# Turning the softmax matrix P of a block-sparse attention with VectorE and SBUF-to-SBUF transfers, values five units late

## The edit

TensorE no longer transposes P. VectorE transposes the 32x32 blocks of `Pn` into `Pb` (new, one buffer for two units), and for every two units SyncE issues sixteen transfers from SBUF to SBUF (32 partitions of 768 bytes each), which move the blocks to the partitions where they belong, into a wider `PTs`. The copy from PSUM on VectorE goes, bank R3 becomes a fourth projection bank, and the value matmuls of a unit follow five units after its scores rather than three; their moving operand is now read as four pieces of 32 columns, 384 elements apart. For row tile 0 the unseen key tile of `Pn` is set to zero.

```diff
@@ -29,6 +29,7 @@
 PAIRS = 8
 KEPT = 10
 ROWS_LAST = 13
+LAG = 5
 XSLOT_A = [0, 1, 2, 3, 4, 5, 6, 7, 0, 1, 2, 3, 4, 5, 7, 0, 1]
 NEG = -1.0e30
 
@@ -254,7 +255,7 @@
     events = {}
     slot = [0]
     marks["banks"] = list(bank["last"])
-    bank["of"] = 3
+    bank["of"] = 4
     bank["at"] = 0
     units = [0]
     at_u = []
@@ -269,21 +270,20 @@
         units[0] += 1
         at_u.append((pr, t))
         late = events.setdefault(k, [])
-        if u >= 3:
-            late.append(lambda: go(("values", u - 3, *at_u[u - 3])))
+        if u >= LAG:
+            late.append(lambda: go(("values", u - LAG, *at_u[u - LAG])))
         late.append(lambda: go(("scores", u, pr, t)))
-        if u >= 2:
-            late.append(lambda: go(("turn", u - 2, *at_u[u - 2])))
         events.setdefault(k + 1, []).append(lambda: go(("exp", u, pr, t)))
         events.setdefault(k + 3, []).append(lambda: go(("norm", u, pr, t)))
+        if u % 2:
+            events.setdefault(k + 3, []).append(lambda: go(("swap", u // 2)))
         return k
 
     def end_units(k):
-        u = units[0] - 1
-        for late, kind, v in ((2, "values", u - 2), (4, "turn", u - 1), (6, "values", u - 1),
-                              (6, "turn", u), (8, "values", u)):
+        u = units[0] - LAG
+        for i, late in enumerate((2, 3, 4, 6, 7)):
             events.setdefault(k + late, []).append(
-                lambda kind=kind, v=v: go((kind, v, *at_u[v])))
+                lambda v=u + i: go(("values", v, *at_u[v])))
 
     xc_free = deque([(0, "proj", PAIRS - 1, 3), (1, "proj", PAIRS - 1, 4),
                      (2, "proj", PAIRS - 1, 4)])
@@ -378,7 +378,6 @@
     xc_free.append((7, "wo", NQ - 1, 3))
 
     bank["of"] = 5
-    bank["last"][3] = ("dve_pt", units[0] - 1)
     bank["last"][4] = ("dve_o", units[0] - 1)
 
     def load_x2(t):
@@ -474,8 +473,9 @@
     xn2T = [at(f"xn2T{g}", xoff[g], 16 * 128 * GROUPS[g][1], BF16) for g in range(NG)]
     Praw = [at(f"Praw{s}", 68 * K + 3072 * s, 768, F32) for s in range(2)]
     Pn = [at(f"Pn{s}", 74 * K + 1536 * s, 768, BF16) for s in range(2)]
-    PTs = [at(f"PTs{s}", 77 * K + 1536 * s, 768, BF16) for s in range(2)]
+    Pb = [at(f"Pb{s}", o, 1536, BF16) for s, o in enumerate((77 * K, 87 * K))]
     ost = [at(f"ost{s}", 80 * K + 1536 * s, 768, BF16) for s in range(3)]
+    PTs = [at(f"PTs{s}", 90 * K + 3072 * s, 1536, BF16) for s in range(2)]
     slab = [120 * K, 96 * K]
     wS = {(n, s): at(f"w{n}S{s}", slab[s] + 8 * K * j, 4096, BF16)
           for j, n in enumerate("kqv") for s in range(2)}
@@ -523,7 +523,6 @@
     p45 = psum("p45", 1024)
     p67 = psum("p67", 1024)
     pT = p67.bitcast(BF16)
-    pPT = R4[3].bitcast(BF16)
     pS = [p67, p45]
     LG = 512
 
@@ -615,6 +614,16 @@
                     s = xslot[("a", t)]
                     e.dma_start(x1d[t * 128:(t + 1) * 128, :], Xa[s][:, :]).then_inc(
                         *S(f"x1_stored{s}").mark(t, 16))
+            elif kind == "swap":
+                v = st[1]
+                sp.wait_ge(S("dve_pb"), 2 * v + 1)
+                if v >= 2:
+                    sp.wait_ge(S("pe_o"), 2 * v - 3)
+                for q in range(4):
+                    for a in range(4):
+                        ins = e.dma_start(view(PTs[v % 2], a * 384, (1, 384), p0=32 * q, p=32),
+                                          view(Pb[v % 2], q * 384, (1, 384), p0=32 * a, p=32))
+                        ins.then_inc(*S(f"p_turned{v % 2}").mark(v, 16))
             elif kind == "values":
                 _, u, pr, t = st
                 g = GROUP_OF[t]
@@ -898,37 +907,24 @@
                                    Qb[s][:, h * NQ * 128 + t * 128: h * NQ * 128 + (t + 1) * 128],
                                    Kb[s][:, key: key + w], start=True, stop=True)
                 ins.then_inc(*S("pe_s").mark(u))
-            elif kind == "turn":
-                _, u, pr, t = st
-                b = u % 2
-                j0, c0, w = unit(t)
-                pe.wait_ge(S("dve_pn"), (u, 1))
-                if u:
-                    pe.wait_ge(S("dve_pt"), u - 1)
-                else:
-                    pe.wait_ge(S(marks["banks"][3][0]), marks["banks"][3][1])
-                for h in range(2):
-                    for j in range(j0, 3):
-                        o = h * 384 + j * 128
-                        ins = e.transpose(pPT[:, o:o + 128], Pn[b][:, o:o + 128], idb[:, :])
-                ins.then_inc(*S("pe_pt").mark(u))
             elif kind == "values":
                 _, u, pr, t = st
                 s = pr % 2
-                b = u % 2
+                b = u // 2 % 2
                 j0, c0, w = unit(t)
                 g = GROUP_OF[t + 1]
-                pe.wait_ge(S("dve_pt"), u)
-                pe.wait_ge(S("act_p"), (min(u + 1, n_units - 1), 1))
+                pe.wait_ge(S(f"p_turned{b}"), u // 2)
+                pe.wait_ge(S("act_p"), (min(u + LAG - 2, n_units - 1), 1))
                 if u >= 2:
                     pe.wait_ge(S("dve_o"), u - 2)
                 pe.wait_ge(S("act_kv"), ("v", pr, g, GROUPS[g][1] - 1))
                 for h in range(2):
                     for j in range(j0, 3):
                         o = (t - 1 + j) * 256 + h * 128
-                        ins = e.matmul(pS[(u + 1) % 2][:, h * 512 + 384:(h + 1) * 512],
+                        ins = e.matmul(pS[(u + LAG) % 2][:, h * 512 + 384:(h + 1) * 512],
                                        Vb[s][:, o:o + 128],
-                                       PTs[b][:, (h * 3 + j) * 128:(h * 3 + j + 1) * 128],
+                                       view(PTs[b], (u % 2) * 192 + (h * 3 + j) * 32,
+                                            (384, 4), (1, 32)),
                                        start=(j == j0), stop=(j == 2))
                 ins.then_inc(*S("pe_o").mark(u))
             elif kind == "wo":
@@ -1049,37 +1045,35 @@
                 a = att[u % 4]
                 dve.wait_ge(S("act_p"), (u, 1))
                 e.reciprocal(a[:, 4:6], a[:, 2:4]).then_inc(*S("dve_rs").mark(u))
+                if u >= 2:
+                    dve.wait_ge(S("dve_pb"), u - 2)
+                if t == 0:
+                    e.memset(view(Pn[b], 0, (384, 2), (1, 128)), 0.0).then_inc(
+                        *S("dve_rs").mark((u, "none")))
                 dve.own(S("dve_rs"))
-                if u >= 2:
-                    dve.wait_ge(S("pe_pt"), u - 2)
                 for h in range(2):
                     e.tensor_scalar_mul(Pn[b][:, h * 384 + c0:(h + 1) * 384],
                                         Praw[b][:, h * 384 + c0:(h + 1) * 384],
                                         a[:, 4 + h:5 + h]).then_inc(*S("dve_pn").mark((u, h)))
-            elif kind == "turn":
-                _, u, pr, t = st
-                b = u % 2
-                j0, c0, w = unit(t)
-                dve.wait_ge(S("pe_pt"), u)
-                if u >= 2:
-                    dve.wait_ge(S("pe_o"), u - 2)
-                if j0:
-                    out, src = (view(x, 128, (384, 2), (1, 256)) for x in (PTs[b], pPT))
-                else:
-                    out, src = PTs[b][:, :], pPT[:, 0:768]
-                e.tensor_copy(out, src).then_inc(*S("dve_pt").mark(u))
+                v = u // 2
+                dve.own(S("dve_pn"))
+                if v >= 2:
+                    dve.wait_ge(S(f"p_turned{v % 2}"), v - 2)
+                e.transpose(view(Pb[v % 2], (u % 2) * 192, (384, 4), (32, 6), (1, 32)),
+                            view(Pn[b], 0, (32, 4), (128, 6), (1, 32))).then_inc(
+                    *S("dve_pb").mark(u))
             elif kind == "values":
                 _, u, pr, t = st
                 g = GROUP_OF[t]
                 a, n = QGROUPS[g]
                 q = ost_of[(pr, g)]
                 dve.wait_ge(S("pe_o"), u)
-                if u + 3 < n_units:
-                    dve.wait_ge(S("pe_s"), u + 3)
+                if u + LAG < n_units:
+                    dve.wait_ge(S("pe_s"), u + LAG)
                 if q >= 3:
                     dve.wait_ge(S(f"o_stored{q % 3}"), ((q - 3) // NG, (q - 3) % NG))
                 e.tensor_copy(view(ost[q % 3], (t - a) * 128, (n * 128, 2), (1, 128)),
-                              view(pS[(u + 1) % 2], 384, (512, 2), (1, 128))).then_inc(
+                              view(pS[(u + LAG) % 2], 384, (512, 2), (1, 128))).then_inc(
                     *S("dve_o").mark(u))
             elif kind == "wo":
                 _, t, cg, i, before = st
```

## What the kernel has to compute

```python
def attn(x, Wq, Wk, Wv, Wo):           # 16 heads of 128
    q, k, v = split_heads(x @ Wq), split_heads(x @ Wk), split_heads(x @ Wv)
    # mask: 0 where |block(i) - block(j)| <= 2 (blocks of 64 rows), else -1e30
    scores = einsum('bhsd,bhtd->bhst', q, k) * 128 ** -0.5 + mask
    P = softmax(scores, axis=-1)
    out = einsum('bhst,bhtd->bhsd', P, v)
    return merge_heads(out) @ Wo
x = x + 0.5 * ffn(layernorm(x))
x = x + attn(layernorm(x), Wq, Wk, Wv, Wo)
x = x + 0.5 * ffn(layernorm(x))
```

## The kernel as it stood

| of the profiled execution (slowest core, core 5) | value |
|---|---|
| its own time | 1889.33 us |
| its span | 1887.8 us (cores 1880.3 to 1887.8) |
| TensorE busy (PE) | 1817.1 us, 96% |
| VectorE busy (DVE) | 776.7 us, 41% |
| ScalarE busy (ACT) | 541.7 us, 29% |
| TensorE's share of the chain that ended last | 91% |
| granted TensorE clock, mean over the span | 0.985 |
| software queue q0, hardware queue q1, share of 16 DMA engines | 32.8%, 10.0% |
| store od<-ost of 192 KB, SyncE, from issue to landing | 4.7 us median |
| DVE reduce for the maximum, mean | 941 ns |
| DVE scaling to `Pn`, one head, mean | 415 ns |
| DVE cast to `ost`, mean | 424 ns |

### One profiled run, no edit

The page is one execution under the profiler, slowest core; times in us unless marked ns, Lnnn a source line. Parts: engine busy times, 40 slices in busy tenths (PEclk is TensorE's granted clock), DMA queues, the critical chain, the costliest instruction groups (busy, mean ns, idle before and its releaser), DMA issues.

```text
span 1887.8 us, 35199 instructions; the slowest of 8 cores (1880.3 to 1887.8 us)
## 1 busy us (share of the span) xinstructions
PE 1817.1 (96%) x13748; PEld 1207.7 (64%) x13748; DVE 776.7 (41%) x1767; ACT 541.7 (29%) x1259; POOL 78.0 (4%) x96
## 2 busy tenths in 40 slices
PE   3889799999999999999999999999999999999998
PEld 2654456655777777777777777876444455655576
DVE  3125554652544453544454444445212432242331
ACT  1222333332433333333333333332000121332331
POOL 2000000000000000000000000010100000000000
PEclk7999899999999999999999999999999999999999
DMA  9932521329806060422406060397595292133012
GB/s 200 170 79 100 179 80 67 146 89 175 171 15 79 9 80 11 56 33 33 56 11 79 13 79 9 58 157 252 170 242 186 42 181 86 49 135 112 26 50 82
DMA packets 130817, 181.64 MB, mean 96 GB/s; under 512 B 3680, under 2 KB 116384, under 8 KB 120032
## 3 DMA queue, kind: packets, MB, share of 16 engines
q0 software_dynamic: 90048, 112.24, 32.8%
q1 hardware_dynamic: 40176, 67.12, 10.0%
q10 hardware_dynamic: 432, 0.05, 0.0%
HBM read 178.37 MB, written 59.77 MB: 126 GB/s over the span
## 4 chain that ended last, share of the span: by engine, by line
PE 91%; DMA 4%; DVE 1%; ACT 1%; issue 1%; POOL 0%; DVEq 0%; ACTq 0%; POOLq 0%; SPq 0%
PE R L876 24%; PE R L801 19%; PE R L871 13%; PE R L943 10%; PE R L851 5%; PE p L801 5%; PE R L832 4%; DMA Ob<-od 2%; PE p L929 2%; PE R L913 2%; PE p L783 2%; PE p L897 2%; DMA W2b<-w2p 1%; PE p L832 1%; PE p L851 1%
## 5 line engine op out<-in xcount | busy, mean ns | idle before, releaser
L876 PE MATMUL R<-xn2T,wkS 128*128 128x384 bf16 (+1 forms) x1536 | 251.5, 317 | 0.0
L871 PE MATMUL R<-wvS,xn2T 128*128 128x256 bf16 x2176 | 250.6, 273 | 0.0
L876 PE MATMUL R<-xn2T,wqS 128*128 128x384 bf16 (+1 forms) x1536 | 238.0, 308 | 0.0
L871 PEld LDWEIGHTS R<-wvS,xn2T 128*128 128x128 bf16 x2176 | 211.6, 98 | 27.3
L943 PE MATMUL R<-Wo,Ob 128*128 128x512 bf16 x1024 | 223.0, 379 | 3.1 <-DMA Ob<-od 3.1
L801 PE MATMUL R<-xnTa,W1a 128*128 128x384 bf16 (+2 forms) x1344 | 210.2, 317 | 7.3 <-ACT xnTa L1123 5.4
L1081 DVE CAST ost<-p 128x256 bf16<-128x256 f32 x128 | 54.3, 424 | 350.7 <-PE p L897 350.7
L876 PEld LDWEIGHTS R<-xn2T,wkS 128*128 128x128 bf16 x1536 | 148.3, 98 | 76.4
L876 PEld LDWEIGHTS R<-xn2T,wqS 128*128 128x128 bf16 x1536 | 148.3, 98 | 68.5
L801 PE MATMUL R<-xnTc,W1c 128*128 128x384 bf16 (+1 forms) x1216 | 185.4, 309 | 0.0
L943 PEld LDWEIGHTS R<-Wo,Ob 128*128 128x128 bf16 x1024 | 99.7, 98 | 121.6 <-issue 3.6
(11 more groups left out here) (103 smaller groups left out, 1794.6 us busy)
## 6 DMA issues: line engine op xcount, KB each, us to landing
Xa<-x POOLq DMA_DIRECT2D x16, 1024.0 KB, 7.4
x1d<-Xa SPq DMA_DIRECT2D x16, 1024.0 KB, 4.0
Xc<-x1d POOLq DMA_DIRECT2D x16, 1024.0 KB, 12.7
y<-Xc SPq DMA_DIRECT2D x15, 1024.0 KB, 4.8
x2d<-Xc SPq DMA_DIRECT2D x10, 1024.0 KB, 6.1
Xc<-x2d POOLq DMA_DIRECT2D x10, 1024.0 KB, 9.6
wkS<-wk POOLq DMA_DIRECT2D x8, 1024.0 KB, 13.6
wqS<-wq POOLq DMA_DIRECT2D x8, 1024.0 KB, 21.5
```

The lines of the kernel that those rows point to most:

```text
L871: ins = e.matmul(bank(i)[:, 0:256], xn2T[g][:, c * sw + k * 128: c * sw + (k + 1) * 128], ws[:, c * 256:(c + 1) * 256], start=(c == 0), st ...
L876: ins = e.matmul(bank(i)[:, 0:w], ws[:, c * 256 + k * 128: c * 256 + (k + 1) * 128], xn2T[g][:, c * sw: c * sw + w], start=(c == 0), stop= ...
```

## On the chip

The edit cost 3.8% of the run time.

The changed kernel takes 1985.56 us (median of 11 runs, 1960.35 to 2088.79 us), the kernel before on the same chips 1916.76 us (median of 10, from 1889.47 us). In some executions of either kernel the cores of one die run at a lower clock; over the others alone the ratio is 1.0385, with a 95% interval of 1.0308 to 1.0461: slower, where 1848 us was forecast. Times also differ in one place ahead of the change: in two of the eight profiled executions, two cores start their first projection matmul at 499 to 503 us rather than 470 to 481.

The account below looks back on a forecast made before the run. TensorE was taken as the bound from 508 to 1337 us; 752 transposes at 57 ns are 43 us, and 1889.6 less 43 is 1847, with the added work off its chain. Forecast 1848 us, range 1838 to 1882.

Parts of the forecast that it names:

- What TensorE saves: On TensorE's chain in the attention, 508 to 1337 us: removing 752 transposes at 57 ns each saves 43 us.
- Reading 219 ns a piece: Duration of one TensorE transpose in the profile; the prediction said it overstates the cost, as transposes overlap.
- The price of a transfer: On SyncE's queue: at most 0.36 us to issue each small transfer, as for the larger store, so 5.8 us for sixteen.
- The landing: After SyncE's issue of the sixteen transfers: 4.7 us, the larger store's median, so about 10.5 us with the issue.
- The time in hand: From the second unit's scaling to its values on TensorE: six projection slots of 2 to 2.7 us, at least 12 us.
- the few us of waits expected at pair changes: In the attention while weight slabs load: little time to spare, so a few us of waits at worst.
- The one with transfers at 1 us each: SyncE or its queue: sixteen need 16 us against 13, giving about 2040 us; slower by over 2% had chance 0.12.
- The milder one: Value matmuls on TensorE at half rate: 0.34 us more per unit, giving 1890 us; within 2% had chance 0.35.

## Review

### Why the prediction missed

**The outcome and its main cause.** The change was forecast to bring the kernel from 1890 to 1848 us; it took 1986 us, 3.9% more than the kernel before on the same chips (ratio 1.0385, 1.0308 to 1.0461). The main cause is SyncE's issuing. Sixteen small transfers for two attention units hold its queue for 10 to 12 us where about 13 pass between two such sets, so P arrives late, above all while weight slabs load and the transfers also land late. TensorE waits for P 59 us per core, and runs for a few us at a lower clock behind the long waits (0.68 of full speed over the 5 us behind one of 7.6 us). With all sixteen transfers still made, but the value matmuls reading V in place of P without waiting, the attention stage (first projection to first Wo matmul) fell from 845 to 786 us (819 before), and the Wo stage behind it from 270 to 260. So late P costs about 69 us.

**What TensorE saves: right.** The prediction said that 752 transposes, 57 ns each by the distance of their starts, cost 43 us, all on TensorE's chain. With P not waited for and the last value step put back to eight slots behind the last scores, core 3 went from its first projection to its first Wo matmul in 783.3 us, 5.4 of them a wait for `Ob`, against 818.8 before. Without that wait it is 40.9 us less, for the 722 transposes that lay in this stage: 57 ns each (56 if 12 value matmuls that moved behind it are allowed for). Reading 219 ns a piece would have given 165 us. The Trainium skill, TensorE: Matmul & The Clock Gate, "PE-mode transpose", has about 275 ns for one in a kernel's context; as a cost on a full TensorE this case measures a fifth of it, and the measurement decides.

**The price of a transfer: the step that failed.** The prediction took the 0.36 us that SyncE needed for a 192 KB store as the most that a small transfer can cost, so 5.8 us for sixteen. Measured, a 24 KB transfer holds SyncE for 0.59 us, and the next starts 0.63 us after it: 10.0 us for sixteen at best on the slowest core, up to 13.3 beside the weight slabs. The store itself showed a part of this: it took 0.36 us with the queue idle before it, as always in the kernel before, and 0.52 us straight behind a transfer. Why the smaller transfer still takes longer is open. Bytes don't matter: with transfers of half the width, the rest left out, the issue took as long on every core, and the kernel 1987 us. The number does: with eight of sixteen left out, at the same bytes as half-width ones, the waits for P fell from 58 to 13 us. So does the queue: with eight issued by SyncE and eight by ScalarE, nothing left out, they fell to 16 us, and the kernel took 1943 us. The landing, priced at 4.7 us, took 1.8 us in the median but 7.4 us in the longest wait, behind the slab loads, and 17.7 us at most, beside later loads. The time in hand, at least 12 us by the prediction, was estimated well: on the slowest core it was 11.9 us or more for all but the last two units (8.2 us), and 12.8 us at the longest wait. But issue and landing took 19 us there, not 10.5, and the few us of waits expected at pair changes were seven waits of 4.5 to 7.6 us. At the longest wait the last issue ended 13.3 us after the last block transpose, so the issue alone would have made TensorE wait, and the late landing made the wait long. The Trainium skill, DMA: Bandwidth & Descriptors, "Rules for kernel authors", advises to coalesce small transfers, since under 64 KB mostly overhead is paid. These are 24 KB, and the trace agrees.

**The rivals.** The one with transfers at 1 us each had the right mechanism and too high a price: it gave 2040 us. At 0.63 us the queue just keeps up on average, so TensorE waits 21 times on the slowest core rather than 64 times. The milder one, value matmuls at half rate for reading pieces of 32 columns, is refuted: in the changed kernel six of them start at 1008.62 us and the scores behind them at 1008.96, 0.34 us as before.

**What was not seen at all.** The prediction didn't look at what the new lag (values five units behind their scores rather than three) does to the end of the attention. The last value step came one slot earlier, and in GpSimd's list the 4 MB of feed-forward weights (W1c) moved ahead of a load of attention outputs (`Ob`) that the Wo matmuls read, together with the wait for the last store of such outputs (`od`). TensorE ran dry for 25 us in the Wo stage. With that step alone put back to eight slots the wait was 3 us, the Wo stage went from 270 to 247 us, and the kernel took 1943 us.

**The sum.** In the two stages: 41 us of transposes gone, 69 us for late P, then 26 us for the order of the loads (23 with P still late). The kernel free of both causes still waits 11 us for `Ob`, 10 more than before; its first load also has to wait for `od` stores that come late. 69 + 26 + 10 - 41 = 64 us, of 67 measured (26.3 in the attention stage, 40.4 in the Wo stage). The remaining 3 us weren't traced to a cause. A kernel with two queues and the last value step back together wasn't tried, so it is open whether the change in some form can beat the kernel before; without the wait for P and with the old order of the loads it is 1.3% faster.

### What to carry to other kernels

Price a transfer twice: its issue, for each instruction and nearly whatever the bytes (here the same at 12 and 24 KB), and its landing, at the time when bulk loads run beside it; then compare the sum with the time between producer and consumer, and the issues with the period of the queue. Take the price of an issue from one that stands straight behind another. A queue that is busy for most of the time is late when work arrives in bunches: issuing took SyncE 79% of the stretch, but sets were ready 7 to 24 us apart (slowest core), and one takes 10 us or more. A tensor engine that was full pays again in its clock behind a long wait. When a lag changes, print the order of every queue at the end of the stage: one slot put 4 MB of weights ahead of the tile that was needed next.

### What the runs showed of the hardware

- SyncE's issue of a 32-partition transfer from SBUF to SBUF: 507 ns at least, and at 768 as at 384 bytes a partition 591 ns median on even cores and 575 ns on odd ones; beside bulk loads of the software queue up to 3.4 us for one (with eight transfers for two units). The stores of 128 and 192 KB took 360 ns in the kernel before, each with the queue idle ahead of it, and 522 ns median amid the transfers.
- Landing of such a transfer: 1.8 us median from its issue, 5 to 7 us in the waits behind weight slabs of 3 MB, 17.7 us at most on the slowest core.
- VectorE's block transpose of 128x768 bf16: 978 ns, against 547 ns for the copy from PSUM that it replaced; with P not waited for, TensorE stayed busy beside it.
- TensorE's moving operand in four pieces of 32 bf16 columns, 384 elements apart, costs no more than a dense one: 57 ns for 128 columns.
